# VectorE's order in the group loop: the weight split, the gates, and the bank of one transpose

### Which function is being tuned?

```python
x = x + attn(cond_lora(x, cond_8))          # linear attention with decays, 16 heads of 16
y = cond2(x, cond_8)                        # one 256x256 matrix for each sequence
# in ffn(y):
h = layernorm(y, ln1_g, ln1_b)
scores = (h @ Wq) . (h @ Wk) / sqrt(16)     # by head, 64 x 64 for each sequence
y = y + (softmax(scores) @ (h @ Wv)) @ Wo
m = layernorm(y, ln2_g, ln2_b)
probs = softmax(m @ Wg)
wts, idx = top_k(probs, 2)
wts = wts / sum(wts)                        # the gates
h1 = gelu(m @ W1 + b1)                      # 8 experts, 256 -> 1024 -> 256
ye = h1 @ W2 + b2
moe_out = sum(wts * ye[idx])
return x + (y + moe_out)
```

### What was edited?

`split_low` moves on VectorE from behind the decayed queries to behind `keep_lora`, ahead of `keep_z2`. The first six steps of `rank_rows` become a function `gates`, which runs behind `route` and ahead of `keep_x1t`; ScalarE's `router`, which gives it its exponentials, moves ahead of the second of the four `exponentials`. The second norm's transposes write bank 7 in place of bank 5: `first_norm` on TensorE no longer waits for `mt_kept`, and `softmax_operands`, which writes bank 7 next, waits for `mt_kept` in place of `ctxt_kept`.

```diff
             def first_norm(i):
                 wait("hn1_made", i * NT + NT)
-                wait("mt_kept", i)
                 to_features(bank[5], hn[:, 0, :, :]).then_inc(s["ht_ready"], 1)
 
             def softmax_operands(i):
                 wait("ht_kept", i + 1)
-                wait("ctxt_kept", i)
+                wait("mt_kept", i)
                 project(bank[7], fk_s, ht).then_inc(s["kb_ready"], 1)
...
             def second_norm(i):
                 wait("m_made", i + 1)
-                to_features(bank[5], m_tm).then_inc(s["mt_ready"], 1)
+                to_features(bank[7], m_tm).then_inc(s["mt_ready"], 1)
...
             def keep_second_norm(i):
                 wait("mt_ready", i + 1)
                 wait("gate_ready", i)
-                nc.scalar.copy(mt[:, :, :], bank[5][:, :].rearrange("p (c t) -> p c t", c=CH)).then_inc(s["mt_kept"], 1)
+                nc.scalar.copy(mt[:, :, :], bank[7][:, :].rearrange("p (c t) -> p c t", c=CH)).then_inc(s["mt_kept"], 1)
...
                 exponentials(h, 0)
-                exponentials(h, 1)
                 if finish:
                     router(g)
+                exponentials(h, 1)
                 exponentials(h, 2)
...
-            def rank_rows(i):
+            def gates(i):
                 def step(ins):
                     then(ins, "route_steps", i * ROUTE_STEPS)
...
                 step(V.reciprocal(two_sum[:, :], two_sum[:, :]))
+
+            def rank_rows(i):
+                def step(ins):
+                    then(ins, "route_steps", i * ROUTE_STEPS)
+
                 wait("scattered", i * (K * NT * 16))
...
                 if begin:
                     keep_lora(i)
                 if finish:
+                    split_low(g)
                     keep_z2(g)
                     finish_z2(g)
...
-                if finish:
-                    split_low(g)
                 if begin:
                     for r in range(NR):
                         keep_scores(i, r)
...
                 if finish:
                     route(g)
+                    gates(g)
                 if begin:
                     keep_x1t(i)
...
             split_low(NG - 1)
             route(NG - 1)
+            gates(NG - 1)
             keep_ranks(NG - 1)
             rank_rows(NG - 1)
```

### Where does the old version spend its time?

The page is one execution under the profiler, slowest core; times in us unless marked ns, Lnnn a source line. Parts: engine busy times, 40 slices in busy tenths (PEclk is TensorE's granted clock), DMA queues, the critical chain, the costliest instruction groups (busy, mean ns, idle before and its releaser), DMA issues.

```text
span 1196.6 us, 31570 instructions
## 1 busy us (share of the span) xinstructions
PE 1042.1 (87%) x10784; PEld 872.0 (73%) x10785; DVE 708.9 (59%) x1778; ACT 444.9 (37%) x924; POOL 387.7 (32%) x391
## 2 busy tenths in 40 slices
PE   4897888989899898998989762299999999999995
PEld 3786677777777777777767551288888888888884
DVE  1402386678777787777877645165555555555552
ACT  1364444344444444444444330133333333323331
POOL 3100122144333343334423344013333333333333
PEclk9899898999999999999999875599999999999998
DMA  8496031333133331333313368563433333333332
GB/s 296 131 335 227 10 115 37 114 141 135 62 111 114 141 132 58 114 118 141 132 49 121 112 238 301 156 178 53 57 52 46 51 52 53 49 53 48 49 53 27
DMA packets 110005, 133.53 MB, mean 112 GB/s; under 512 B 61232, under 2 KB 99184, under 8 KB 102416
## 3 DMA queue, kind: packets, MB, share of 16 engines
q1 hardware_dynamic: 90032, 108.58, 28.0%
q0 software_dynamic: 14496, 19.18, 9.5%
q10 hardware_dynamic: 5440, 5.28, 1.3%
HBM read 63.42 MB, written 59.36 MB: 103 GB/s over the span
## 4 chain that ended last, share of the span: by engine, by line
PE 46%; issue 24%; DVE 15%; DMA 8%; POOL 4%; SPq 1%; ACT 1%; POOLq 0%; DVEq 0%; ACTq 0%
PE bank L537 46%; DVE w_all L1201 4%; DMA w_all<-w_split 4%; DVE hid_s L1335 3%; DMA out<-ys,tails 2%; DVE w_all L1195 2%; POOL shift L462 1%; POOL rstd L467 1%; DMA rows_by_expert<-pad_row 1%; DVE w_all L1209 1%; DVE w_all L1221 1%; POOL rstd L454 1%; DVE w_all L1216 1%; DVE w_all L1191 1%; DVE w_all L1249 1%
## 5 line engine op out<-in xcount | busy, mean ns | idle before, releaser
L537 PE MATMUL bank<-w_all 32*128 32x64 f32 (+5 forms) x6016 | 447.9, 280 | 63.4 <-DVE base L1171 16.4
L537 PEld LDWEIGHTS bank<-w_all 32*128 32x128 f32 (+4 forms) x6016 | 354.0, 159 | 138.2 <-issue 62.0
L537 PE MATMUL bank<-sxt,w_all 128*128 128x256 f16 x1872 | 212.2, 274 | 37.0 <-DMA tails<-rows_by_expert 36.8
L1109 ACT ACTIVATE stage<-bank,b_all 128x256 f32<-128x256 f32 x312 | 130.7, 470 | 269.7 <-PE bank L537 268.6
L537 PEld LDWEIGHTS bank<-sxt,w_all 128*128 x1872 | 183.3, 98 | 59.9 <-issue 37.6
L537 PE MATMUL bank<-w_all,hid_s 128*128 x1872 | 210.8, 273 | 2.3 <-DVE hid_s L1468 0.8
L537 PEld LDWEIGHTS bank<-w_all,hid_s 128*128 128x128 f16 x1872 | 181.9, 98 | 26.4 <-issue 5.0
L526 POOL DMA_INDIRECT out<-ys,tails x78 | 128.0, 1641 | 34.5 <-issue 33.2
L1466 DVE CAST hid_s<-stage 128x512 f16<-128x512 f32 x156 | 67.3, 431 | 90.8 <-ACT stage L1109 85.9
L1468 DVE TENSOR_TENSOR hid_s<-stage,hid_s 128x512 f16<-128x512 f32 x156 | 108.3, 694 | 5.4
L449 POOL TENSOR_TENSOR pool_tick<-pool_tick 128x1 f32<-128x1 f32 x94 | 20.3, 215 | 267.5 <-DVE ys L1482 132.9
(11 more groups left out here) (158 smaller groups left out, 1045.9 us busy)
## 6 DMA issues: line engine op xcount, KB each, us to landing
stage<-fw SPq DMA_DIRECT2D x16, 1024.0 KB, 6.9
z_weights<-w_all SPq DMA_DIRECT2D x8, 2048.0 KB, 8.2
w_all<-z_weights SPq DMA_DIRECT2D x16, 1024.0 KB, 8.4
w_split<-hid_s SPq DMA_DIRECT2D x16, 1024.0 KB, 4.9
w_all<-w_split SPq DMA_DIRECT2D x8, 2048.0 KB, 8.8
w_all<-x_t SPq DMA_DIRECT2D x16, 256.0 KB, 2.9
out<-acc ACTq DMA_DIRECT2D x16, 256.0 KB, 2.1
sxt<-rows_by_expert SPq DMA_TRANSPOSE x156
```

The costliest lines, as they stand in the source:

```text
L537: return nc.tensor.matmul(o, l, r, start=first, stop=last, skip_group_check=True)
L1109: last = A(hid[:, f, :], bank[n][:, (f % 2) * TB:(f % 2 + 1) * TB], ACT.Gelu_apprx_tanh, scale=1.0 / W_SCALE, bias=b1_all[:, bass.ds(e, 1) ...
```

### How long did it take before?

| | |
|---|---|
| median of 3 runs | 1199.04 us (1198.0 to 1206.77) |
| profiled execution | 1198.33 us, span 1196.6 us |
| TensorE matmul busy | 1042.1 us, 87% |
| VectorE busy | 708.9 us, 59% |
| ScalarE busy | 444.9 us, 37% |
| GpSimd busy | 387.7 us, 32% |
| granted TensorE clock, mean | 0.955 |
| chain that ended last | PE 46%, issue 24%, DVE 15%, DMA 8% |

### Faster or slower?

Change in run time: +1.1%.

| | before | after |
|---|---|---|
| median | 1197.84 us (1191.61 to 1206.77, 9 runs) | 1211.95 us (1198.33 to 1225.16, 9 runs) |
| ratio to before | | 1.011, 95% interval 1.0071 to 1.015 |
| profiled execution, span | 1198.33 us, 1196.6 us | 1214.06 us, 1212.3 us |
| granted TensorE clock, mean | 0.955 | 0.941 |

What follows compares the result with a forecast made beforehand. TensorE was taken as nearly the bound, a change being worth only the waits it shortens: 10 us (masked scores), about 4 us (gates, net), nothing (bank) and about 2 us (drain) sum to 16 us, giving 1183 us, range 1174 to 1191 us.

Steps and rivals of the forecast that it cites:

- The gates cost the residual 0.15 us: Ahead of the first residual: six gate steps, 1.3 us, go into 1.77 us of VectorE idle; residual may slip 0.15 us.
- A late residual costs what it is late, and no more: Start of a pass: the load of x slips with the residual, 0.15 us, set against shortened waits; no clock term.
- The wait for the weighted values: TensorE's transposes wait 5.2 us behind the gate steps; moving the gates wins about 4 us net over the loop.
- Moving the low half frees 10 us: Between decayed queries and masked scores: nearly all of TensorE's wait goes, 0.73 us a pass, 10 us over fourteen passes.
- The gap in front of the second residual takes the low half for nothing: Ahead of the second residual VectorE idles 3.48 us for TensorE, so the 3.24 us low half fits at no cost.
- The other bank is worth nothing: Second norm's copy: its 8.6 us wait shortens by half at most, TensorE then waits for decayed queries; counted as nothing.
- The drain wins 2 us: Behind the loop: gates leave the drain's serial path once or twice, about 2 us.
- The way to the other side: Gates push residual, load of x and next pass by 1.3 us each: 8 us more, 1207 us; slower by over 1%: 0.04.

### Why was the prediction wrong?

The forecast was 1183 us, faster, by 16 us of shortened waits; the kernel took 1211.95 us against 1197.84 us. The main cause of the measured outcome is TensorE's clock. The gates in front of the residual make it late, the load of x hangs on the residual, and TensorE's idle time at the start of a pass grows from 0.3 to 0.6 us (12 of 14 passes) to 1.2 to 1.6 us (13 of 14). Behind 7 of these 13 the eight matmuls that follow take 3.5 us or more in place of 1.99 us, and where the clock was read there it was 0.50 for about 3 us; in 6 passes a stretch in the middle is slow too, and 9 of 13 passes take 39 to 41 us in place of 37.5 us. The slow stretches cost 17.7 us more than before in the profiled loop, of which 16.2 us are left as its loss when the other gains and losses are taken in. With three useless matmuls put into that idle time, and every delay left as it is, the kernel took 1189.95 us and the loop's granted clock was 1.00 in place of 0.96 (0.99 before the change). With the gates alone moved it took 1222.62 us, and with the gates alone put back 1194.19 us.

**The gates cost the residual 0.15 us.** This step failed first. I set six steps, 1.3 us in all, against VectorE's idle time of 1.77 us in front of the residual, with the exponentials late in it. VectorE waited 0.58 us for the exponentials, but the product of the exponentials with their reciprocal sum took 0.97 us in place of 0.17 us, because GpSimd worked on the shifts at that time: it started at 378.19 us and ended at 379.16 us, when GpSimd's two operations had ended at 379.13 us. From TensorE's start of the stretch that holds the output projection to the residual it took 1.98 us before (407.41 to 409.39) and 2.88 us after (377.00 to 379.88), so the residual is 0.90 us late and not 0.15 us. With the two products replaced by reciprocals that read one tensor, the residual was 0.26 us late and the kernel took 1202.7 us. The same collision was in the trace before: VectorE's low half of the weight took 2.28 us in 10 of 14 passes and 3.24 us in the pass that I read, where GpSimd's operation ran from 398.11 to 399.23 us beside it. The Trainium skill, "SBUF — State Buffer", section "SBUF: two separate sides", says that VectorE and GpSimd share a pair of ports as an exclusive lock, held for the whole instruction, and that a VectorE instruction with two SBUF inputs needs it against a GpSimd operation that reads SBUF. This case's trace agrees: 0.97 us for the product, and 0.25 us for a reciprocal of the same tile in the same place.

**A late residual costs what it is late, and no more.** This is the second step that failed, and the one that made the kernel slower: I took waits as times that add and subtract, and put the clock at nothing without a reason. The wait for the weighted values did go, as I said (4 us net of the residual's slip), from 6.4 us in the loop's passes to nothing, and the wait for x took its place with 11.1 us more (18.8 less 7.7); two idles of 0.5 us became one of 1.4 us. At the full clock this is nearly an even trade: the shortest pass is 37.48 us against 37.35 us. The delay's own price at the full clock is 0.76 us in a pass, for with the gates behind the residual, and the rest as in the change, the shortest pass is 36.72 us. That kernel took 1196.06 us, with an interval that takes in the time before, so the 16 us were not there even without the delay. What I left out is that one idle of 1.4 us can take the clock down where two of 0.5 us mostly do not. The trace before held the sign of it: one pass of 43.4 us, with a wait for x of 1.95 us and 3.77 us for the matmuls behind it. The Trainium skill, "TensorE: Matmul & The Clock Gate", section "HAM oscillation — how this bites in real kernels", tells of a kernel that waits some 3 to 5 us for a DMA between blocks of matmuls and pays for the clock's way back at each block. This case's trace agrees in kind, but with shorter waits and not at each of them: the clock was 0.50 from 266.6 to 269.6 us behind a wait of 1.55 us, and stayed at 1.00 behind one of 1.43 us.

**Moving the low half frees 10 us.** Mis-sized: the wait for the masked scores fell from 11.5 us to 8.1 us over 100 to 690 us. VectorE now idles 2.22 us at the place that the low half left, for TensorE's own scores are not ready; an operation of 2.28 us was already covered there. Only the four passes in which it took over 3.2 us, beside GpSimd, showed a wait of some 1.4 us in place of 0.55 us. I had read one such pass and the mean of all. What was won is that the low half no longer ran beside GpSimd, and the move was not needed for it: with the gates moved and the low half in its old place, the wait fell as far, from 11.0 us to 7.9 us over 143 to 690 us.

**The gap in front of the second residual takes the low half for nothing.** Right: 2.28 us of work, and 1.9 us or more of idle left in each pass of the loop.

**The other bank is worth nothing.** Right. The wait for the second norm's copy, 10.1 us, is gone; the wait for the first norm's rows rose from 1.8 to 6.7 us and that for the decayed queries from 9.7 to 14.5 us over the same 100 to 690 us, 9.7 us together.

**The drain wins 2 us.** Not shown. Behind the last load of x the profiled execution wins 2.9 us, near the forecast, but with the gates put back to their place it still wins 1.9 us, so most of it does not come from the gates, and its cause is open.

**The way to the other side.** I named it: the gates push the residual and the load of x. I gave it 8 us, from 1.3 us in each pass less 10 us, and thought it unlikely. The push was 0.9 us; at the full clock it took back what the other waits gave, and the loss came from the clock.

### What carries over to other kernels?

Before an operation is moved, read which engine runs beside the new place: a VectorE product of two tiles in SBUF stood still for 0.8 us there, beside GpSimd. Where TensorE is near its bound, count not only how long it waits but how long it idles at once: two idles of 0.5 us became one of 1.4 us, which was nearly even at the full clock, and the slow stretches cost 17.7 us more in the profiled loop. And price a wait by the shortest pass and by what the releasing engine itself waited for, not by its total.

### What did the runs show of the hardware that was not expected?

The clock fell behind 7 of the 13 idles of 1.2 to 1.6 us, not behind all: under the change a wait of 1.43 us at 383.84 us left it at full, and with the gates behind the residual a wait of 0.43 us that ended at 257.04 us was followed by 3.63 us for the same eight matmuls. So the length of the idle does not settle it alone, and what does is open; so is why the filled wait at the start of a pass also kept the clock up in its middle. Useless matmuls in a wait that could not be shortened made this kernel 22.0 us faster than without them, and 0.65% faster than before the change. The parts do not add up either: the whole change took 1211.95 us and the gates moved alone 1222.62 us (4 runs, and the intervals overlap), though the split and the bank without the gates moved nothing that can be measured. Why is open.
